# The second attention by pairs of heads: two heads of one tile of rows in a step

## The chip, the cores and the metric

The kernel runs on one core of one Trainium2 chip. The metric is the time on the device in microseconds (us). Before the change three runs took 1123.93 to 1126.78 us, with a median of 1124.1 us.

## The reference

The program is a network of two layers; each has a cross attention and a mixture of experts. The part that matters is the attention of the second layer. `x` has 4 batches of 512 rows and 256 columns, `context` 4 batches of 1024 rows; there are 4 heads of 64 columns.

```
q = layernorm(x) @ Wq                    # 512 x 256 per batch
k, v = split(context @ Wkv)              # 1024 x 256 each
attn = softmax(where(mask, q_h @ k_h^T / 8, -inf))   # per head: 512 x 1024
x = x + concat_h(attn @ v_h) @ Wo
```

The mixture of experts that follows takes `layernorm(x)`, chooses two of eight experts per row, and adds their weighted output. Its bias table `fc2_b` (`b2` in the kernel) is 8 x 256.

## The kernel before

The kernel is written for the engines directly: each engine has its own list of instructions, in an order written out by hand, and semaphores are the only ties between them. There is no planner. `attention1` is the stage of the change. TensorE (PE) multiplies and transposes, ScalarE (ACT) copies the high part of a value out of PSUM and takes exponentials, VectorE (DVE) takes maxima, inversions and the low parts (value minus high part), GpSimd (POOL) normalises the probabilities, takes the context's low parts and prepares the mask, and SyncE (SP) issues the loads. Most products are made of high and low parts, three products for one (`three`, `three_passes`).

The unit of work is one head `h` and one tile `t` of 128 rows: 16 units `u = 4h + t` per batch (`UB`). A unit goes through `scores` (6 products of 64 contracted rows and 512 columns into the buffer `sc[u % 2]`), `maximum` (DVE), `exponentials` (ACT), `invert` (DVE), the scaling on POOL, `turn` (8 transposes through the two buffers `tp`), `high_parts` (ACT), `low_parts` (DVE) and `values` (8 products per unit into `av[h % 2]`). PE's `step(b, more, u)` issues the scores of unit u, the turn of unit u - 3 (`LAG = 3`, so `PB = 4` buffers `prob`) and one half of the values of an earlier pair of tiles. The next batch's key projections `k_proj` (one per buffer `sc`) and query projections `q_proj` (in `av[0]`, the second behind the copies of the first) stand at the end of a batch, beside the last three turns. `begin` follows: scores of units 0, 1 and 2, the value projections `v_proj` (through `tp`) and the output projection `project` of the batch before. When a head is complete, ACT copies half of it (`head_low`) and DVE adds the halves (`head_sum`), in two different steps.

Batches 0 to 2 are one loop body (`Fori`) on every engine, the last stands by itself. In front of `attention1`, `layer_norm_stats` with the tag `n2` is a block of its own: DVE combines the statistics, ACT takes the root. SP's loads are issued after that block: `Wq`, `Wkv`, `Wo`, the whole context of a batch (1 MB, one buffer `ctx_t`), the mask, and in the second batch the biases of the last expert stage. ACT waits for all three weights together (`w_in` of 48). The lines of the profile: L680 is `three_passes` (scores, key, query and value projections), L744 `turn`, L757 `values`, L788 `project`, L685 `turn_x`, L952 `maximum`, L966 `low_parts`, L971 `head_sum`, L853 `exponentials`, L860 `high_parts`, L867 `head_low`, L842 `q_high`, L641 `ctx_low`.

Of the kernel before, what the change touches and what calls it, by code (L numbers as in the profile page):

```python
# [8 lines left out]
BF16 = mybir.dt.bfloat16  # L9
# [8 lines left out]
P = 128  # L18
# [13 lines left out]
LAG = 3  # L32
PB = LAG + 1
# [59 lines left out]
def layer_norm_stats(nc, m, tag, have_bn):  # L93

    with (nc.semaphore(f"{tag}_bn_done") as s_st, nc.semaphore(f"{tag}_stat_step") as s_v,
          nc.semaphore(f"{tag}_sqrt_done") as s_sq, nc.Block() as block):
        @block.vector
        def _(dve):
            if not have_bn:
                for t in range(T):  # L100
                    nc.vector.bn_stats(m.bn[:, t, :], m.x[:, t, :]).then_inc(s_st, 1)
                dve.wait_ge(s_st, T)
            mean_e, m2_e, mean_o, m2_o = (m.bn[:, :, k] for k in (1, 2, 4, 5))
            nc.vector.tensor_tensor(m.mean2[:], mean_e, mean_o, ALU.add).then_inc(s_v, 1)
            nc.vector.tensor_tensor(m.diff[:], mean_e, mean_o, ALU.subtract).then_inc(s_v, 1)
            nc.vector.tensor_tensor(m.m2[:], m2_e, m2_o, ALU.add).then_inc(s_v, 1)
            dve.wait_ge(s_v, 3)
            nc.vector.tensor_scalar(m.mean[:], m.mean2[:], 0.5, None, ALU.mult).then_inc(s_v, 1)
            nc.vector.scalar_tensor_tensor(m.dd[:], m.diff[:], 0.25, m.diff[:], ALU.mult, ALU.mult).then_inc(s_v, 1)
            dve.wait_ge(s_v, 5)  # L110
            nc.vector.scalar_tensor_tensor(m.var[:], m.m2[:], 1.0 / D, m.dd[:], ALU.mult, ALU.add).then_inc(s_v, 1)
            dve.wait_ge(s_sq, 1)
            nc.vector.reciprocal(m.rstd[:], m.std[:]).then_inc(s_v, 1)
# [430 lines left out]
def attention1(nc, m, dram):  # L544
# [5 lines left out]
    with ExitStack() as ctx:  # L550
# [5 lines left out]
        ctx_t = sb("ctx_t", [P, KD, M])  # L556
        ctx_hi, ctx_lo = (sb(f"ctx_{p}", [P, KD, M], F32R) for p in ("hi", "lo"))
        mask = sb("mask", [P, TB, M], U8)
        mfin = sb("mfin", [P, M], BF16)
# [4 lines left out]
        prob = [sb(f"prob{q}", [P, M]) for q in range(PB)]  # L564
        pt_hi, pt_lo = (sb(f"pt_{p}", [P, JC, S], F32R) for p in ("hi", "lo"))
        att_lo = sb("att_lo", [HD, S])
        att_t = sb("att_t", [P, KD, S])
        wq = sb("wq", [P, KD, D])
        wq_hi, wq_lo = (sb(f"wq_{p}", [P, KD, D], F32R) for p in ("hi", "lo"))
        wkv = sb("wkv", [P, KD, 2 * D])  # L570
        wkv_hi, wkv_lo = (sb(f"wkv_{p}", [P, KD, 2 * D], F32R) for p in ("hi", "lo"))
        wo = sb("wo", [P, KD, D])
        UB = H * TB
        nmax = sb("nmax", [P, PB])
        rsum = sb("rsum", [P, PB])
        rinv = sb("rinv", [P, PB])

# [15 lines left out]
        CTX_STEP, TURN_X = 10, (11, 15)  # L593
        NORM_STEP = 5

# [1164 lines left out]
```

## Time and profile before

| | |
|---|---|
| median of three runs | 1124.1 us |
| the profiled execution | 1124.21 us, span 1122.4 us |
| PE busy | 960.4 us (86%) |
| weight loads of PE | 837.5 us (75%) |
| DVE busy | 620.6 us (55%) |
| ACT busy | 506.7 us (45%) |
| POOL busy | 418.8 us (37%) |
| second attention | about 452.5 to 800.8 us of the span |
| mean granted TensorE clock | 0.933 of full |

The span is the time between the first and the last instruction of the profiled execution. An engine's busy time counts its compute instructions alone. A start and a duration of one instruction are given as the trace has them; products on PE are pipelined, so the step from one start to the next is what each costs, and it is shorter than the duration. In brackets behind a row stands how long the engine stood idle before it, and what released it.

### The profile page before, as it was taken

The numbers are of one execution on the slowest core, as the hardware profiler recorded it, in microseconds if no ns is written. First come the engines' busy times: TensorE is split into PE (matmuls) and PEld (weight loads), VectorE is DVE, ScalarE is ACT, GpSimd is POOL, SyncE is SP. The second block draws the span as 40 slices with busy tenths as digits, with TensorE's granted clock in tenths as the row PEclk, the third lists the DMA queues.
The fourth block names the chain that finished last, engine by engine and source line by source line (L and its number), as shares of the span: only waits on it lengthen the run. The fifth ranks groups of instructions, "written<-read, shape, count | busy, mean of one in ns | idle before, by whom it ended". The sixth has DMA issues, their size and how long they took to land. (4 is left out here: it accounts for less than half of the span.)

```text
span 1122.4 us, 20148 instructions
## 1 busy us (share of the span) xinstructions
PE 960.4 (86%) x6248; PEld 837.5 (75%) x6249; DVE 620.6 (55%) x1355; ACT 506.7 (45%) x1052; POOL 418.8 (37%) x344
## 2 busy tenths in 40 slices
PE   0589989885999990389999899899777999999996
PEld 0388879873899980268778778778656999999995
DVE  2365464247455558357567577477585444445443
ACT  1342423133444440257457457456465455545552
POOL 0444325000455540424524425323004555555543
PEclk9999999986899996599999999999968999999998
DMA  5342110045566645310020020000494666666662
GB/s 170 126 140 73 38 38 1 1 126 174 179 230 231 232 155 159 131 59 1 2 75 0 0 75 0 0 24 1 134 305 157 205 215 188 190 211 205 190 185 53
DMA packets 66344, 131.32 MB, mean 117 GB/s; under 512 B 7632, under 2 KB 50000, under 8 KB 61168
## 3 DMA queue, kind: packets, MB, share of 16 engines
q1 hardware_dynamic: 53808, 110.13, 28.6%
q0 software_dynamic: 12480, 20.48, 7.5%
q8 instruction: 30, 0.49, 0.2%
q14 instruction: 26, 0.21, 0.1%
HBM read 108.95 MB, written 21.64 MB: 116 GB/s over the span
## 5 line engine op out<-in xcount | busy, mean ns | idle before, releaser
L1426 PEld LDWEIGHTS d_hps<-d_xg_t,d_xw 128*128 128x128 f32 x1248 | 147.4, 194 | 4.0 <-DVE d_xg_t L1619 2.6
L1426 PE MATMUL d_hps<-d_xg_t,d_xw 128*128 128x128 f32 x1248 | 147.9, 278 | 1.9 <-DVE d_xg_t L1619 1.9
L659 POOL TENSOR_SCALAR c_prob<-c_prob,c_rinv 128x1024 f32<-128x1024 f32 x64 | 71.9, 1123 | 192.6 <-DVE c_rinv L959 191.7
L1337 ACT ACTIVATE x<-d_hps,b 128x128 f32<-128x128 f32 x312 | 89.1, 368 | 120.8 <-PE d_hps L1426 120.8
L1436 PE MATMUL d_yps<-d_w,d_hid_hi 128*128 x312 | 116.8, 407 | 3.5 <-DVE d_hid_lo L1628 3.5
L952 DVE CUSTOM_DVE_ANT_0 c_prob<-c_sc,c_minf 128x1024 f32<-128x1024 f32 x64 | 78.3, 1223 | 52.2 <-PE c_sc L680 51.4
L1263 POOL DMA_INDIRECT out_x<-d_y,d_take_slot x39 | 66.4, 1703 | 108.1 <-DMA out_x<-d_y,d_take_slot 60.0
L860 ACT ACTIVATE c_pt_hi<-c_tp 128x512 fp32r<-128x512 f32 x128 | 70.0, 596 | 68.1 <-PE c_tp L744 67.6
L966 DVE TENSOR_TENSOR c_pt_lo<-c_tp,c_pt_hi 128x512 fp32r<-128x512 f32 x128 | 81.5, 678 | 16.5 <-ACT c_pt_hi L860 16.5
L853 ACT ACTIVATE c_prob<-c_prob,c_nmax 128x1024 f32<-128x1024 f32 x64 | 73.8, 1153 | 36.9 <-DVE c_nmax L952 36.9
L1439 PE MATMUL d_yps<-d_w,d_hid_lo 128*128 x312 | 81.9, 283 | 0.0
L1426 PEld LDWEIGHTS b_hps<-b_xg_t,b_w 128*128 128x128 f32 x624 | 76.7, 195 | 4.7 <-DVE b_xg_t L1616 2.0
L1426 PE MATMUL b_hps<-b_xg_t,b_w 128*128 128x128 f32 x624 | 78.4, 280 | 1.3 <-DVE b_xg_t L1616 1.2
L744 PEld LDWEIGHTS c_tp<-const,c_prob 128*128 128x128 f32 x512 | 55.2, 141 | 24.6 <-issue 19.0
L744 PE MATMUL c_tp<-const,c_prob 128*128 128x128 f32 x512 | 70.7, 280 | 2.3 <-DVE c_pt_lo L966 1.5
L1436 PEld LDWEIGHTS d_yps<-d_w,d_hid_hi 128*128 128x128 f32 x312 | 59.5, 191 | 13.8 <-issue 4.0
L1334 ACT ACTIVATE b_hid<-b_hps 128x256 f32<-128x256 f32 x78 | 30.0, 384 | 77.9 <-PE b_hps L1426 77.9
L1436 PE MATMUL b_yps<-b_w,b_hid_hi 128*128 x156 | 61.4, 416 | 2.1 <-DVE b_hid_lo L1628 2.1
L1246 POOL DMA_INDIRECT d_xg<-rows,d_take_slot x39 | 37.3, 957 | 69.4 <-DVE d_take_slot L1587 57.8
L1246 POOL DMA_INDIRECT b_xg<-rows,b_take_slot x39 | 38.2, 979 | 66.3 <-DVE b_take_slot L1587 54.7
L1439 PEld LDWEIGHTS d_yps<-d_w,d_hid_lo 128*128 128x128 f32 x312 | 59.8, 192 | 1.8
L1646 DVE TENSOR_TENSOR d_yb<-d_yps,b 128x256 f32<-128x256 f32 x39 | 16.6, 425 | 79.7 <-PE d_yps L1436 79.7
(318 smaller groups left out, 2302.8 us busy)
## 6 DMA issues: line engine op xcount, KB each, us to landing
d_xw<-in_w SPq DMA_DIRECT2D x39, 1024.0 KB
b_w<-in_w SPq DMA_DIRECT2D x47, 512.0 KB, 8.5
d_w<-in_w SPq DMA_DIRECT2D x8, 1024.0 KB, 12.1
a_raw<-in_ctx_t SPq DMA_DIRECT2D x4, 1024.0 KB, 5.2
a_raw<-in_ctx SPq DMA_DIRECT2D x4, 1024.0 KB, 5.3
ybuf<-a_zero SPq DMA_DIRECT2D x2, 2048.0 KB, 14.0
b_ysum<-ybuf SPq DMA_DIRECT2D x8, 512.0 KB, 8.7
c_ctx_t<-in_ctx_t SPq DMA_DIRECT2D x4, 1024.0 KB, 6.5
```

Source lines behind the costliest of these rows:

```text
L659: nc.gpsimd.tensor_scalar(prob[w][:], prob[w][:], rinv[:, w:w + 1], 1.0, ALU.mult, ALU.mult).then_inc(s["prob_ready"], 1)
L744: mm = nc.tensor.transpose(tp[half][:, j * P:(j + 1) * P], prob[u % PB][:, at:at + P], ident)
L853: nc.scalar.activation(prob[w][:], prob[w][:], ACT.Exp, scale=-1.0, bias=nmax[:, w:w + 1], accum_out=rsum[:, w:w + 1]).then_inc(s["exp_don ...
L860: nc.scalar.activation(pt_hi[:, half * 4:half * 4 + 4, t * P:(t + 1) * P], tp[half][:].rearrange("p (j i) -> p j i", i=P), ACT.Copy).then_ ...
L952: nc.vector.tensor_tensor_reduce(out=prob[w][:], in0=sc[u % 2][:], in1=minf[:, t, :], scale=-1.0, scalar=BIG, op0=ALU.add, op1=ALU.min, ac ...
L966: nc.vector.tensor_tensor(pt_lo[:, js, t * P:(t + 1) * P], tp[half][:].rearrange("p (j i) -> p j i", i=P), pt_hi[:, js, t * P:(t + 1) * P] ...
L1246: nc.gpsimd.indirect_dma_start(out=xg[n % GATHERS][:], out_offset=None, in_=dram["rows"], in_offset=bass.IndirectOffsetOnAxis(ap=take_slot ...
L1263: nc.gpsimd.indirect_dma_start(out=dram["out"], out_offset=at, in_=y[n % LANES][:], in_offset=None, compute_op=ALU.add).then_inc(scattered ...
L1337: op = nc.scalar.activation(hid[q][:, h * FH + c, :], src[:, c, :], ACT.Gelu_apprx_tanh, bias=b1[:, ds(e, 1), h * FH + c])
L1426: mm = nc.tensor.matmul(hps[j % 2][h][:, c * P:(c + 1) * P], w1[j % WL][:, k, at:at + P], xg_t[j % 2][:, k, :], start=(k == 0), stop=(k == ...
L1436: both = lambda: nc.tensor.matmul(out[:].rearrange("p s d -> p (s d)"), hid_hi[j % 2][:, c, :], w2[:, ds(e, 1), c, :, :].rearrange("p a s ...
L1439: low = lambda: nc.tensor.matmul(out[:, 0, :], hid_lo[j % 2][:, c, :], w2[:, ds(e, 1), c, 0, :].rearrange("p a d -> p (a d)"), start=False ...
```

## The change

The unit of work becomes a pair of heads and one tile of rows: 8 periods `u = 4 hp + t` per batch (`UP`), each with two sides, `unit(b, u, side)`. `scores(b, u)` issues the six products of head 0 of the pair into `sc[0]` and then the six of head 1 into `sc[1]`, behind one wait; only the last product signals. PE's period is scores of u, turn of (u-1, 0), both parts of the values of one pair of tiles (16 products), turn of (u-1, 1). There are now two sets of `pt_hi` and `pt_lo`, one per side.

Key and query projections are made by pair of heads: c = 0 before the batch's first scores, c = 1 in the middle of the batch, each in a `border` in which `k_proj` uses `sc[0]` and `q_proj` `sc[1]`. The turn of x uses `tp` instead of `av`, before the border into the next batch. DVE's and ACT's orders follow; `head_low` and `head_sum` of heads 0 and 1 stand in periods 6 and 7 between the two sides.

The statistics block `n2` is dropped; its chain (`stats_chain`) is the first thing that DVE does inside the stage, and the table for the root is loaded at the end of the first expert stage. SP's loads start with `Wkv`, then the two halves of the context (one each for `ctx_in0` and `ctx_in1`), `Wq`, the mask and `Wo`, with a semaphore for each weight. `Wkv`, `Wq` and the first batch's second context half land in `prob` buffers. The mask is prepared in place, without `mfin`, two tiles late in a batch and two early in the next (`late`, `early`). The table `b2` moves to the last expert stage and is loaded there behind the rows.

```diff
@@ attention1, PE
+                def scores(b, u):
+                    hp, t = divmod(u, TB)
+                    if t == 0:
+                        pe.wait_ge(s["k_lo"], b * KD + hp + 1)
+                        pe.wait_ge(s["q_lo"], b * KD + hp + 1)
                     else:
-                        pe.wait_ge(s["max_done"], b * UB + u - 1)
+                        pe.wait_ge(s["max_done"], unit(b, u, 0))
+                    for side in range(2):
+                        rows = slice(side * HD, (side + 1) * HD)
+                        for half in range(2):
+                            hs = slice(half * 512, (half + 1) * 512)
+                            for n, (qx, kx) in enumerate(three(q_hi, q_lo, k_hi, k_lo)):
+                                mm = nc.tensor.matmul(sc[side][:, hs], qx[rows, hp, ts], kx[rows, hp, hs],
+                                                      start=(n == 0), stop=(n == 2))
+                def border(b, c, last_b, last_u):
+                    pe.wait_ge(s["ctx_lo"], b * KD + KD)
+                    pe.wait_ge(s["max_done"], unit(last_b, last_u, 0) + 1)
+                    k_proj(b, c)
+                    if c == 0:
+                        pe.wait_ge(s["xn_lo"], b * KD + KD)
+                    turn(last_b, last_u, 0)
+                    pe.wait_ge(s["max_done"], unit(last_b, last_u, 1) + 1)
+                    q_proj(b, c)
+                    values(last_b, last_u + 1)
+                    scores(b, 4 * c)
+                    turn(last_b, last_u, 1)
                 def begin(b, before):
+                    if before:
+                        values(b - 1, 9)
+                        values(b - 1, 10)
                     v_proj(b, 0)
                     v_proj(b, 1)
                     scores(b, 1)
                     v_proj(b, 2)
                     v_proj(b, 3)
+                    for side in range(2):
+                        turn(b, 0, side)
+                    scores(b, 2)
+                    for side in range(2):
+                        turn(b, 1, side)
+                        if before:
+                            project(b - 1, side)
                 def batch(b, more):
+                    for u in range(3, UP):
+                        if u == TB:
+                            border(b, 1, b, 3)
+                            continue
+                        scores(b, u)
+                        turn(b, u - 1, 0)
+                        values(b, u)
+                        turn(b, u - 1, 1)
                     if more:
+                        pe.wait_ge(s["xn_ready"], b * TB + TB + TB)
+                        for k in range(KD):
+                            pe.wait_ge(s["pt_lo"], unit(b, UP - 2, 1) * 2 + k + 3)
+                            turn_x(b + 1, k)
+                        border(b + 1, 0, b, UP - 1)
                         begin(b + 1, True)
@@ attention1, DVE
+                def border(b, c, last_b, last_u):
+                    k_low(b, c)
+                    low_parts(last_b, last_u, 0)
+                    q_low(b, c)
+                    maximum(b, 4 * c, 0)
+                    low_parts(last_b, last_u, 1)
+                    maximum(b, 4 * c, 1)
+                    invert(b, 4 * c, 0)
+                    invert(b, 4 * c, 1)
                 def begin(b, before):
                     if before:
+                        head_sum(b - 1, 2)
                     v_low(b, 0)
                     v_low(b, 1)
+                    maximum(b, 1, 0)
+                    if before:
+                        head_sum(b - 1, 3)
+                    maximum(b, 1, 1)
+                    invert(b, 1, 0)
                     v_low(b, 2)
+                    invert(b, 1, 1)
                     v_low(b, 3)
...
                 def batch(b, more):
+                    for u in range(3, UP):
+                        if u == TB:
+                            border(b, 1, b, 3)
+                            continue
+                        for side in range(2):
+                            maximum(b, u, side)
+                            if side:
+                                invert(b, u, 0)
+                            low_parts(b, u - 1, side)
+                            if side == 0 and u in (6, 7):
+                                head_sum(b, u - 6)
+                        invert(b, u, 1)
@@ attention1, ACT
+                    for u in range(3, UP):
...
+                        for side in range(2):
+                            high_parts(b, u - 1, side)
+                            exponentials(b, u, side)
+                            if side == 0 and u in (6, 7):
+                                head_low(b, u - 6)
@@ attention1, SP
+                sp.dma_start(wkv, dram["Wkv"].rearrange("(k p) d -> p k d", p=P)).then_inc(s["wkv_in"], 16)
+                load_ctx(0, 0)
+                load_ctx(0, 1)
+                sp.dma_start(wq, dram["Wq"].rearrange("(k p) d -> p k d", p=P)).then_inc(s["wq_in"], 16)
+                load_mask(0)
+                sp.dma_start(wo[:], dram["Wo"].rearrange("(k p) d -> p k d", p=P)).then_inc(s["wo_in"], 16)
@@ experts, SP, behind the two writes of rows
+                if not first:
+                    sp.dma_start(b2[:], dram["b2"].partition_broadcast(P)).then_inc(s["b2_in"], 16)
@@ build
-            if tag in ("n0", "n2"):
-                layer_norm_stats(nc, m, tag, tag == "n2")
+            if tag == "n0":
+                layer_norm_stats(nc, m, tag)
```

## Rows read from the trace of the kernel before

**Rows 1.** Busy time by stretch: stretch, length, PE, PEld, DVE, ACT, POOL (instructions), clock, DMA.
```profile
452.50:484.00 31.50, 13.23 (x45) 10.17 (x46) 10.09 (x19) 10.44 (x13) 13.43 (x10) 0.65 0.48 162
484.00:801.00 317.00, 301.26 (x1796) 245.26 (x1795) 210.16 (x406) 181.24 (x315) 111.06 (x94) 0.98 0.05 17
```
**Rows 2.** PE's waits in 505 to 780: total us, times, longest.
```profile
PE c_av L680 <- DVE c_att_t L971: 6.8, 3, 2.3
```
**Rows 3.** Order of time on PE, one unit: start us, duration us, engine, line, what.
```profile
505.20 0.49 PE L680 MATMUL c_sc<-c_k_hi,c_q_hi 64*128 64x512 f32 x1
505.53 0.39 PE L680 MATMUL c_sc<-c_k_lo,c_q_hi 64*128 64x512 f32 x1
...
506.46 0.39 PE L680 MATMUL c_sc<-c_k_hi,c_q_lo 64*128 64x512 f32 x1
506.78 1.09 PE L744 MATMUL c_tp<-const,c_prob 128*128 128x128 f32 x8
507.63 1.19 PE L757 MATMUL c_av<-c_pt_lo,c_v 128*128 128x256 f32 x8
508.75 0.50 PE L680 MATMUL c_sc<-c_k_hi,c_q_hi 64*128 64x512 f32 x1
```
**Rows 4.** Order of time: a last score product, its maximum, its exponential.
```profile
510.02 0.39 PE L680 MATMUL c_sc<-c_k_hi,c_q_lo 64*128 64x512 f32 x1
...
510.62 1.23 DVE L952 CUSTOM_DVE_ANT_0 c_prob<-c_sc,c_minf 128x1024 f32<-128x1024 f32 x1 [0.67 <-PE c_sc L680]
...
512.00 1.15 ACT L853 ACTIVATE c_prob<-c_prob,c_nmax 128x1024 f32<-128x1024 f32 x1
```
**Rows 5.** Order of time: a head's copy behind an exponential; the output projection.
```profile
533.86 1.15 ACT L853 ACTIVATE c_prob<-c_prob,c_nmax 128x1024 f32<-128x1024 f32 x1
...
535.13 0.59 ACT L867 ACTIVATE c_att_lo<-c_av 64x512 f32<-64x512 f32 x1
...
568.64 3.72 PE L788 MATMUL c_av<-c_wo,c_att_t 128*128 128x256 f32 x16
```
**Rows 6.** Busy time by stretch, at the first and the second batch border.
```profile
555.00:560.00 5.00, 4.63 (x17) 4.06 (x18) 1.01 (x2) 0.60 (x1) 0.00 (x0) 0.66 0.00 0
635.00:640.00 5.00, 2.90 (x15) 2.44 (x16) 2.27 (x4) 0.60 (x1) 0.00 (x0) 1.00 0.00 0
```
**Rows 7.** The query copies at the first and the third batch border: count, duration ns, starts.
```profile
L842 ACT ACTIVATE c_q_hi<-c_av x2: 597/597/597, 557.4 to 561.0; 128x512 fp32r<-128x512 f32 x2
...
L842 ACT ACTIVATE c_q_hi<-c_av x2: 597/598/598, 720.0 to 723.0; 128x512 fp32r<-128x512 f32 x2
```
**Rows 8.** Order of time in the lead-in.
```profile
454.70 0.38 SPq L607 DMA_DIRECT2D c_wq<-in_Wq  x1
...
464.29 5.09 POOL L641 TENSOR_TENSOR c_ctx_lo<-c_ctx_t,c_ctx_hi 128x1024 fp32r<-128x1024 f32 x2 [39.39 <-ACT c_ctx_hi L830]
...
469.52 0.77 PE L680 MATMUL c_sc<-c_ctx_hi,c_wkv_hi 128*128 128x512 f32 x1 [11.09 <-POOL c_ctx_lo L641]
...
483.80 0.46 PE L680 MATMUL c_sc<-c_k_hi,c_q_hi 64*128 64x512 f32 x1 [1.50 <-DVE c_q_lo L937]
```
**Rows 9.** Order of time at the end of the stage.
```profile
781.78 0.39 PE L680 MATMUL c_sc<-c_k_hi,c_q_lo 64*128 64x512 f32 x1
...
784.43 1.16 PE L744 MATMUL c_tp<-const,c_prob 128*128 128x128 f32 x8 [0.29 <-DVE c_pt_lo L966]
...
785.10 1.14 ACT L860 ACTIVATE c_pt_hi<-c_tp 128x512 fp32r<-128x512 f32 x2
...
786.57 1.16 PE L744 MATMUL c_tp<-const,c_prob 128*128 128x128 f32 x8
...
799.40 1.40 DVE L130 BATCH_NORM_STATS2 bn<-x 128x6 f32<-128x256 f32 x4
```
**Rows 10.** DMA issues in 450 to 485: count, size, median us to landing.
```profile
c_wkv<-in_Wkv SPq DMA_DIRECT2D x1, 512.0 KB, 3.8
```
**Rows 11.** Chain of waits behind the second attention: the first gather.
```profile
844.37 2.97 DMA d_xg<-rows,d_take_slot
```

More of the change, by code:

```diff
@@ L98, in _ @@
         def _(dve):
[L99 to L113, printed above, removed]
+            for t in range(T):
+                nc.vector.bn_stats(m.bn[:, t, :], m.x[:, t, :]).then_inc(s_st, 1)
+            dve.wait_ge(s_st, T)
+            stats_chain(nc, m, dve, s_v, s_sq)
         @block.scalar
@@ L669, in _ @@
                     mask_tile(0, t)
+                early(0, False)
                 with pool.Fori(0, B - 1) as b:
-                    batch(b, True)
-                batch(B - 1, False)
+                    late(b, True)
+                    early(b + 1, True)
+                late(B - 1, False)
             @block.tensor
@@ L783, in project, with values @@
-                def project(b):
-                    pe.wait_ge(s["att_ready"], b * H + H + 1)
-                    for t in range(TB):
+                def values(b, period):
+                    hp, pair, side = value_part(period)
+                    pe.wait_ge(s["pt_lo"], unit(b, hp * TB + pair * 2 + 1, side) * 2 + 4)
+                    if pair == 0:
+                        if hp == 0:
+                            pe.wait_ge(s["x_ready"], b * 2 + 2)
+                        else:
+                            pe.wait_ge(s["att_ready"], b * H + side + 2)
+                    ts = slice(pair * 2 * P, (pair + 1) * 2 * P)
+                    for part in range(2):
+                        for j in range(JC):
+                            mm = nc.tensor.matmul(av[side][:, ts], v2[:, j, hp * 2 + side, :], (pt_hi, pt_lo)[part][side][:, j, ts],
+                                                  start=(part == 0 and j == 0), stop=(part == 1 and j == JC - 1))
+                    if pair:
+                        mm.then_inc(s["av_done"], 1)
@@ L1020, in batch @@
                     if more:
+                        for k in range(KD):
+                            x_low(b + 1, k)
+                        border(b + 1, 0, b, UP - 1)
                         begin(b + 1, True)
                     else:
-                        head_sum(b, H - 1)
-                        add_projection(b)
+                        for side in range(2):
+                            low_parts(b, UP - 1, side)
+                        head_sum(b, 2)
+                        head_sum(b, 3)
@@ L1025, in batch @@
+                        for half in range(2):
+                            add_projection(b, half)
                         new_stats(b)
+                stats_chain(nc, m, dve, s["stat"], s["sqrt_done"])
                 for t in range(TB):
@@ L1319, in _ @@
                 if not first:
[L1320 removed]
+                    act.wait_ge(m.bias_in, 48)
                     act.wait_ge(m.out_ready, 16 * (B + 1))
```

420 lines of the change are left out of this document (199 added, 221 removed).

## The prediction

> **What bounds the kernel now.** I read the busy time by stretch first, then PE's waits, then single stretches in order of time. The change touches the second attention, from 452.5 us to 800.8 (the last batch statistics, 799.40 plus 1.40 [rows 9]). In 484 to 801 us PE is busy 301.3 of 317.0 us at a granted clock of 0.98, VectorE 210.2, ScalarE 181.2, GpSimd 111.1 [rows 1]: the stage is bound by what PE issues in order, plus its waits. The lead-in is the opposite: PE busy 13.2 of 31.5 us at clock 0.65 [rows 1]. In 505 to 780 PE waits 10.4 us in four groups; the largest, 6.8 at three batch borders, is shown [rows 2].
>
> One unit (one head, 128 rows) takes 3.55 us on PE, 505.20 to 508.75 [rows 3]. Its six score products step at 0.231 us ((506.46 - 505.53) / 4), the first step takes 0.33, and 0.32 pass from the last to the transposes; these take 0.85, eight value products of half the columns 1.12, where eight steps of 0.12 would be 0.95 [rows 3]. A round trip from the 128-row form to the 64-row form and back thus costs 0.10 + 0.09 + 0.17 = 0.36 us beyond plain steps. A batch is 16 units (56.9), 24 key products (5.5), 12 query products (2.9), 48 value projections at 0.12 (5.8), the turn of x (0.7), the output projection (3.65 [rows 5]): 75.4 us. From the query copies of one batch to the next stand (720.0 - 557.4) / 2 = 81.3 us [rows 7]; beyond 75.4 that is 3.5 of waits, 1.1 of clock (two of three borders at 1.7, below) and 1.3 of small losses.
>
> **The steady period of the new order.** A period is two heads of one tile: 12 score products, a turn, 16 value products, a turn, with one round trip instead of two. Let 0 be the start of the last score product. PE turns at 0.31, has values at 1.16, the second turn at 3.23, and is ready for scores at 4.25; 12 products take 0.33 + 10 x 0.231 = 2.64. PE alone needs 6.83 to 6.9 us against 2 x 3.55 = 7.1.
> VectorE, in its order: the first maximum starts at 0.60 (510.62 against 510.02) and is complete after 1.23, of which the last 0.08 lie beside its next instruction [rows 4]; two low parts take 1.2. They wait for ScalarE's high parts, which start 0.67 after the transposes [rows 9] and lead them by 0.63, hidden by the maximum. So maximum 0.60, low parts 1.75, second maximum 2.94, complete 4.16, and 0.15 to PE: 4.31. The next tile's scores wait for this second maximum, as both score buffers now belong to one tile. Period 4.31 + 2.64 = 6.95, bound by VectorE by a hair: a gain of 0.15 per pair.
>
> **Where cover is lost** (same clock of 0):
> - Middle border: between the scores of the fifth tile and the next scores stands only one turn. PE is free at 1.16, the second maximum releases it at 4.31: wait 3.15. The query low part costs 0.3 before.
> - Head sums: in tiles 6 and 7 VectorE's head sum stands between the two maxima and waits for ScalarE's copy, behind the exponential. That starts 1.38 after the maximum (512.00 against 510.62 [rows 4]), at 2.05; the copy 1.27 later (533.86, 535.13 [rows 5]), the sum 0.62 after: 3.94. The second maximum starts at 4.54, not 2.94: PE waits 1.65 in tile 6.
> - Turn of x: in tile 7 the same delay puts the low parts of the unit before at 5.77; PE stands from 4.08 to 6.55, and 0.25 between the two halves: 2.7.
> - Begin of a batch: the first transposes wait for all four value low parts. The last stands behind the second inversion of tile 1: second maximum of tile 1 at 2.35 (a head sum of 0.6 before it), exponential 3.77 (behind a value copy) to 5.04, inversion, value copy 0.6, low part 0.68: 6.5. PE, after 24 value projections, is free at 3.17: wait 3.3. In before a unit's scores lay in this gap.
> - The two turns of tile 0 then stand side by side: 2.14 from turn to turn as in 784.43, 786.57 [rows 9], against 0.85 of work; with the second half 1.5.
> Together 12.6 with the 0.3, against 3.5 in before. The work is 75.4 - 8 x 0.36 = 72.5 (72.9 step by step, which I take). A batch costs 72.9 + 12.4 + 1.0 of small losses = 86.3 before any loss of clock, against 81.3 with it.
>
> **Lead-in.** The separate statistics block goes, so SP's loads move from 454.70 [rows 8] to the stage's start, about 452.1, and the key/value weights come first: 512 KB took 3.8 us [rows 10], so they are there at 455.9, and the context halves of the same size 1.3 to 1.6 apart behind them, 457.2 and 458.8. GpSimd's two low parts (5.09 together [rows 8]) run from 458.4 to 463.4: the key projection starts at 463.5, not 469.5. Only 12 key products (5.1 cold) and 6 query products (1.5) stand before the copies: first scores at 472.1 instead of 483.8 [rows 8], 11.7 earlier. Of this, 4.1 us of products only move to the first batch's middle border; they are in that border's count.
>
> **Sum.** First scores 472.1. To the last score product of tile 3, with the begin's waits but no head sums: 27.9. Three batches: 258.9. The last batch to its last score product: 14.2 (with a border's key and query products), 6.95, 6.95, 8.6, small losses 0.4: 37.1. The end, 19.0 in before (781.78 to 800.8 [rows 9]), keeps 48 value products and two late turns: 22.5. End 818.5 against 800.8: +17.7.
> The clock: at the first border PE stood 2.3 us [rows 2] and the grant was 0.66 of full in 555 to 560, between 1.2 and 2.4 GHz, which costs 0.34 x 5 = 1.7; at the second border it stayed 1.00 [rows 6]. The new order has some 11 waits of 2.7 to 3.3. At two falls in three these are 7, each partly inside another wait (0 to 1.7); I take 0.65: +4.5 (ends 0 and 13).
> From one head's last score product to the next head's first no row stands, as two heads are never adjacent. Upper end: the step within one head, 0.231 [rows 3]. Lower end: full overlap of one product, 0.231 x 32 = 7.4 less. I take the nearest row, the step, and keep -7.4 for the range.
> The Trainium skill, "TensorE: Matmul & The Clock Gate", Part 3, says that matmuls on different row groups overlap, with starts some 4 ns apart, yet start strictly in order; no run of before shows it. By it only that one product per pair overlaps, and the sum would be 7 lower.
> Last expert stage: a bias table of 1 MB is now loaded behind the rows in SP's queue, ahead of the first weights. The path runs over VectorE's slots to the gather at 844.37 [rows 11]. 0 if the 1 MB fits into the queue's idle time, 3 (the time of 1 MB at the rate above) if it delays the gather; I take 0.5.
> The mask written in place and the context loads in halves lie beside: the second context low part ends at 2.2 in tile 7, PE needs it at 7.5.
> Total +17.7 + 4.5 + 0.5 = +22.7. The profiled execution took 1124.2 us (span 1122.4), 0.1 above the median, so the sum holds for both: 1124.2 + 22.7 = 1146.9, I say **1147**.
>
> **Rivals.**
> 1. *The border products of the two heads overlap.* For: other rows, another buffer; against: no row. 1147 - 7.4 = 1139.5. Chance 0.22.
> 2. *The clock falls at every wait, or at none.* 1155.5 or 1142.5: the forecast's own spread.
> 3. *The two heads' products run beside one another throughout*, the other side: if the second head's six are taken ahead, a period loses 6 x 0.231 = 1.39, also where VectorE binds, since the scores stand in that chain: 32 x 1.39 = 44, so 1103. It decides from 0.7 per pair. Against: products step in written order [rows 3]. Chance 0.06.
> 4. *The new waits are covered.* If value low parts and second maxima come so early that a batch's waits stay near 6, not 12.4: 1147 - 4 x 6.4 = 1121. For: VectorE is 66% busy. Against: the written order puts just these behind one another. Chance 0.07.
>
> **How the numbers follow.** Forecast 0.65, rivals 1, 3, 4: 0.22, 0.06, 0.07. A measurement tells 0.3%, 3.4 us, from no change. Slower by more: 0.65 + 0.22 = 0.87. Faster: rival 3 and half of rival 4, 0.09; within: the rest, 0.04. The likeliest case's own range is 1142 to 1156. With rival 1 and 1 to 2 us of error per batch, 1131 to 1157.
>
> **What would show it.** PE idle 3.1 us before the scores of the sixth tile, behind VectorE's maximum; 3.3 before a batch's first transposes, behind the value low part; 2.5 before the turn of x; 1.65 before the scores of tile 7; steady periods of 6.95; first scores near 472; query copies of successive batches 86 to 89 us apart; a lower granted clock in the stage. The prediction is wrong if that distance is below 80, if the step between the heads is near 0 (rival 1) or twelve products take far less than 2.6 (rival 3), or if first scores come later than 478.

## The result, and the profile after

The changed kernel took **1139.6 us** (median of four runs, 1136.7 to 1140.6), the kernel before 1125.4 beside it: ratio 1.0117, 95% interval [1.009, 1.0143]. It is slower, by 14 us where 23 were forecast. The profiled execution took 1136.7 us at a mean granted clock of 0.916. Below, "grant" is the granted TensorE clock as a share of full, tiles are counted from 0 as in the code (where the prediction writes "the sixth tile" it is tile 5), and the step from one tile to the next is the time between their first score products.

From run to run the stage begins some 5 us earlier or later, since what lies ahead of it varies. So I measure the second attention within each trace, from the statistics' first sum (`mean<-bn`) to the last batch statistics. In before that is 452.58 to 799.40 [rows 9], 346.8 us.

The changed kernel, order of time: start us, duration us, engine, line, what, and the idle time before with its releaser.

```profile
451.81 0.19 DVE L94 TENSOR_TENSOR mean<-bn 128x16 f32<-128x16 f32 x1 [1.45 <-PEq L1793]
...
460.59 2.79 POOL L650 TENSOR_TENSOR c_ctx_lo<-c_prob,c_ctx_hi 128x1024 fp32r<-128x1024 f32 x1
463.52 0.77 PE L703 MATMUL c_sc<-c_ctx_hi,c_wkv_hi 128*128 128x512 f32 x1 [6.77 <-POOL c_ctx_lo L650]
...
471.31 0.46 PE L753 MATMUL c_sc<-c_k_hi,c_q_hi 64*128 64x512 f32 x1 [1.71 <-DVE c_q_lo L997]
...
810.32 1.41 DVE L133 BATCH_NORM_STATS2 bn<-x 128x6 f32<-128x256 f32 x4
```

The stage takes 810.32 - 451.81 = **358.5 us, 11.7 more**, though its first scores come at 471.31 and not at 483.80 [rows 8]. The stage behind it is 324.7 us in after (1135.0 - 810.3) and 323.0 in before (1122.4 - 799.4); over all the runs below it lies between 320.9 and 326.1, so nothing can be read from that.

Busy time by stretch, the same kernel (columns as in [rows 1]), then PE's waits (total, times, longest) in 471 to 812 us:

```profile
471.30:811.70 340.40, 290.37 (x1814) 249.44 (x1814) 220.96 (x408) 187.12 (x317) 113.62 (x96) 0.91 0.06 18
```

```profile
PE c_sc L753 <- DVE c_nmax L1013: 19.2, 9, 2.9
PE c_tp L766 <- DVE c_v L1003: 9.0, 3, 3.0
PE c_tp L708 <- DVE c_pt_lo L1027: 7.4, 3, 2.7
PE c_tp L766 <- DVE c_pt_lo L1027: 4.4, 8, 1.2
```

Against [rows 1] PE is busy 11 us less, in a longer stretch, at a grant of 0.91 instead of 0.98. The longest waits are those announced: before scores behind the maximum, before the first transposes of a batch behind the value low part, before the turn of x behind the low parts. Each of them in order of time, at the first places:

```profile
511.19 1.09 PE L766 MATMUL c_tp<-const,c_prob 128*128 128x128 f32 x8
515.17 0.79 PE L753 MATMUL c_sc<-c_k_hi,c_q_hi 64*128 64x512 f32 x1 [2.88 <-DVE c_nmax L1013]
...
532.77 0.50 PE L753 MATMUL c_sc<-c_k_hi,c_q_hi 64*128 64x512 f32 x1 [1.89 <-DVE c_nmax L1013]
...
541.50 1.52 PE L708 MATMUL c_tp<-const,c_xn 128*128 128x128 f32 x8 [2.68 <-DVE c_pt_lo L1027]
...
569.56 1.91 PE L766 MATMUL c_tp<-const,c_prob 128*128 128x128 f32 x8 [2.99 <-DVE c_v L1003]
572.03 1.25 PE L766 MATMUL c_tp<-const,c_prob 128*128 128x128 f32 x5 [0.56 <-DVE c_pt_lo L1027]
```

What was not forecast shows in one block of twelve score products. After, order of time on PE:

```profile
561.27 0.50 PE L753 MATMUL c_sc<-c_k_hi,c_q_hi 64*128 64x512 f32 x1
561.61 0.39 PE L753 MATMUL c_sc<-c_k_lo,c_q_hi 64*128 64x512 f32 x1
561.84 0.39 PE L753 MATMUL c_sc<-c_k_hi,c_q_lo 64*128 64x512 f32 x1
561.85 0.61 PE L753 MATMUL c_sc<-c_k_hi,c_q_hi 64*128 64x512 f32 x2
562.19 0.51 PE L753 MATMUL c_sc<-c_k_lo,c_q_hi 64*128 64x512 f32 x2
562.42 0.50 PE L753 MATMUL c_sc<-c_k_hi,c_q_lo 64*128 64x512 f32 x2
562.65 0.39 PE L753 MATMUL c_sc<-c_k_hi,c_q_hi 64*128 64x512 f32 x1
...
563.11 0.39 PE L753 MATMUL c_sc<-c_k_hi,c_q_lo 64*128 64x512 f32 x1
```

From first to last start 1.84 us, where 2.64 were taken (eleven plain steps are 2.54, and the first step takes 0.1 more). Three rows stand for two products each. One chain of six starts at 561.27 and steps on at 0.23; a second starts at 561.85, 0.34 to 562.19 and then at 0.23 to 563.11: its first step is as long as the first step of a head in [rows 3]. So the second head's first product starts beside the third of the first head, and its first three are taken ahead of the first head's last ones. The trace leaves out buffer numbers; that the later chain is the second head rests on these steps, and on the first experiment.

One more piece of work was not in the forecast's account of the waits. In each of the first three batches VectorE normalises rows of the next batch's x ahead of the first maximum of tile 6, and again ahead of that of tile 7. In tile 6 of the first batch, whose last score product starts at 526.00:

```profile
526.36 1.47 DVE L126 TENSOR_SCALAR c_xn<-x,mean,rstd 128x256 f32 x2
...
527.75 1.21 DVE L1013 CUSTOM_DVE_ANT_0 c_prob<-c_sc,c_minf 128x1024 f32<-128x1024 f32 x1
```

The maximum starts 1.75 us behind that product, not 0.60. The step from tile 6 to tile 7 is 8.6 us in these batches and 7.61 in the last, which has no next x.

### The profile page after: what moved, and what is told of

It reads as the page before. It is cut to its first block and busy times, and to the rows that moved or that the text cites. A ratio compares the mean times of both kernels' runs of the same rounds, so it can differ in the third digit from the quotient of the medians.

```text
span 1135.0 us, 20190 instructions
## 1 busy us (share of the span) xinstructions
PE 945.0 (83%) x6248; PEld 838.0 (74%) x6249; DVE 630.0 (56%) x1355; ACT 511.3 (45%) x1053; POOL 419.7 (37%) x344
## 5 line engine op out<-in xcount | busy, mean ns | idle before, releaser
L766 PE MATMUL c_tp<-const,c_prob 128*128 128x128 f32 x512 | 80.1, 306 | 19.2 <-DVE c_v L1003 9.0
L766 PEld LDWEIGHTS c_tp<-const,c_prob 128*128 128x128 f32 x512 | 64.6, 156 | 36.0 <-issue 25.8
L753 PE MATMUL c_sc<-c_k_hi,c_q_hi 64*128 64x512 f32 x128 | 52.8, 485 | 21.5 <-DVE c_nmax L1013 19.2
L1528 PE MATMUL b_yps<-b_w,b_hid_hi 128*128 x156 | 61.4, 415 | 2.1 <-DVE b_hid_lo L1709 2.1
L1729 DVE TENSOR_TENSOR d_yb<-d_yps,d_b 128x256 f32<-128x256 f32 x39 | 16.6, 425 | 80.7 <-PE d_yps L1528 80.7
```

Of the source, the lines that this page charges most:

```text
L766: mm = nc.tensor.transpose(tp[half][:, j * P:(j + 1) * P], prob[(2 * u + side) % 4][:, at:at + P], ident)
L1528: both = lambda: nc.tensor.matmul(out[:].rearrange("p s d -> p (s d)"), hid_hi[j % 2][:, c, :], w2[:, ds(e, 1), c, :, :].rearrange("p a s ...
```

## The experiments

All were timed beside before (medians of 1124.8 to 1125.8). "Stage" is the length defined above, from one execution of each kernel.

| kernel | us, median | ratio to before | stage, us | grant in it |
|---|---|---|---|---|
| before | 1125.4 | | 346.8 | 0.98 |
| after | 1139.6 | 1.0117 [1.009, 1.0143] | 358.5 | 0.91 |
| e1_interleave | 1120.8 | 0.9962 [0.994, 0.9984] | 339.9 | 0.93 |
| e2_filler | 1126.2 | 0.9998 [0.9981, 1.0014] | 345.1 | 0.97 |
| e3_values_first | 1130.8 | 1.0035 [1.0017, 1.0053] | 353.2 | 0.92 |
| e4_headsum_late | 1127.8 | 1.0021 [0.9993, 1.0048] | 346.8 | 0.92 |
| e5_separate | 1199.0 | 1.0655 [1.062, 1.069] | 419.9 | 0.85 |
| e6_late_lead | 1141.1 | 1.0152 [1.0119, 1.0186] | 365.5 | 0.90 |
| e7_three | 1106.2 | 0.9827 [0.9802, 0.9852] | 325.4 | 0.95 |
| e8_three_filler | 1097.7 | 0.9749 [0.9689, 0.9809] | 317.7 | 0.99 |
| e9_separate_filler | 1168.1 | 1.0362 [1.0288, 1.0436] | 385.9 | 0.94 |
| e10_product_ahead | 1142.0 | 1.0168 [1.0118, 1.0218] | 361.0 | 0.92 |
| e11_best | 1098.8 | 0.9771 [0.9715, 0.9826] | 320.4 | 0.97 |
| e12_best_filler | 1094.4 | 0.9712 [0.9687, 0.9737] | 313.0 | 0.99 |

(Grants are from the first scores to the end of the batch statistics.)

### The score products in turn

```diff
-for side in range(2):
-    for half in range(2):
-        for n, (qx, kx) in enumerate(three(q_hi, q_lo, k_hi, k_lo)):
+for half in range(2):
+    for n, (qx, kx) in enumerate(three(q_hi, q_lo, k_hi, k_lo)):
+        for side in range(2):
```

> The changed kernel with the twelve score products of a period issued head by head in turn (first head's product, second head's product, and so on) instead of six and six. In the changed kernel's trace the second head's six products start beside the third of the first head's, so that twelve take 1.84 us from first to last start instead of 2.64. Theory A (products on different rows of the array run beside one another, limited by how far ahead of the running product the queue looks): in turn, all six pairs overlap, first to last start about 1.3 to 1.5, and 32 periods lose 0.4 to 0.6 each, 10 to 18 us less than the changed kernel if VectorE's chain contains the scores; time 1121 to 1130. Theory B (the overlap of three products is a limit of the array's ports): still about 1.84, time 1137 to 1142.

Order of time on PE:

```profile
520.37 0.51 PE L753 MATMUL c_sc<-c_k_hi,c_q_hi 64*128 64x512 f32 x2
520.71 0.40 PE L753 MATMUL c_sc<-c_k_lo,c_q_hi 64*128 64x512 f32 x2
...
521.63 0.39 PE L753 MATMUL c_sc<-c_k_hi,c_q_lo 64*128 64x512 f32 x2
```

All six pairs run side by side, 1.26 us from first to last: the time of one head alone in before [rows 3]. The waits kept their size (c_nmax 19.2 us in 9, c_v 9.0 in 3), and tile 5's step to tile 6, where nothing else changed, is 5.57 us in the first batch, at full grant. The stage lost 18.6 us, and 32 x (1.84 - 1.26) = 18.6. That the two agree to the tenth is chance. Most steps at full grant lose what the block loses: tile 0 to 1 and tile 4 to 5 become 0.53 shorter in every batch. The next tile's scores wait for the second maximum, and this starts behind the last score product, so the block stands in VectorE's chain too. But from tile 6 to 7, where the normalisation of x stands ahead of the maximum, nothing arrives in the second and third batch (8.6 before and after), and from tile 3 to 4 only 0.13 in the last three. Elsewhere the clock gave more: tile 5 to 6 went from 8.99, 9.05 and 7.51 to 5.57, 6.96 and 5.52 in the first, second and last batch.

### Unread products in the three long waits

```diff
+if u == 5: fill(24, av[0][:, 256:512])       # ahead of scores(b, 5)
+fill(20, av[0][:, 256:512])                  # ahead of the turn of x
+if before: pe.wait_ge(s["att_ready"], (b - 1) * H + H + 1)
+fill(16, av[0][:, 256:512])                  # ahead of the first transposes of a batch
```

`fill(n, out)` issues n bf16 products of 256 columns whose result nothing reads. The added wait keeps them from overwriting `av[0]` before the last head sum has read it.

> The changed kernel with products whose result is never read issued into PE's three long waits of a batch: 24 before the scores of the sixth tile, 20 before the turn of x, 16 before the first transposes (256 columns each, about 0.11 us at the full clock, so 2.6, 2.2 and 1.7 us in waits of 3.1, 2.7 and 3.0). Theory A (the waits pull the clock down; the stage's clock of 0.91 against 0.98 is their work): the stage's clock returns to 0.97 or more and the time falls by 10 to 20 us, to 1120 to 1130, with the waits for VectorE still there. Theory B (the clock falls for another reason, as the denser score products, or costs nothing where VectorE binds): the clock stays near 0.91 or the time stays within 4 us of 1139.

Busy time by stretch around the second middle border, first of after, then of this kernel:

```profile
594.00:600.00 6.00, 3.28 (x21) 2.47 (x20) 3.39 (x5) 2.21 (x4) 0.00 (x0) 1.00 0.00 0
600.00:607.00 7.00, 6.76 (x26) 5.71 (x27) 2.69 (x8) 2.82 (x5) 4.32 (x4) 0.53 0.00 0
```

```profile
594.00:600.00 6.00, 5.90 (x47) 4.94 (x46) 3.38 (x7) 2.21 (x4) 0.00 (x0) 1.00 0.00 0
600.00:607.00 7.00, 6.74 (x51) 5.64 (x48) 4.68 (x11) 3.85 (x7) 4.34 (x4) 1.00 0.00 0
```

In after PE is busy 3.28 of the 6 us with the wait in them, and the next 7 us run at 0.53, near 1.2 GHz: tile 5's step to tile 6 takes 9.05 us there. With the wait filled the grant stays at full and the step takes 6.13. This run only adds work and one wait, so what it gives back is clock: 13.4 us by the medians, 13.4 by the stage. A part is still lost; the grant was 0.71 in 571 to 581.

### Value products ahead of the scores at the middle border

```diff
-scores(b, u); turn(b, u - 1, 0); values(b, u); turn(b, u - 1, 1)
+values(b, u); scores(b, u); turn(b, u - 1, 0); turn(b, u - 1, 1)    # u == 5 only
```

> The changed kernel with the 16 value products of the sixth tile's period issued before its scores instead of behind them, once a batch. They fill 2.0 of the wait of 3.1 us there; what they leave behind is a shorter turn-to-turn stretch. Theory A (what binds there is VectorE's chain from maximum to maximum, and the wait costs by the clock that it pulls down): the scores start at the same distance from the ones before, and only the half-rate stretch behind them goes: 1.5 to 3.4 us per batch, 6 to 13 in all, 1127 to 1134. Theory B (the wait costs as idle time of PE): 2 us per batch, 8 in all, and the scores of the next tiles start earlier with the clock as it was.

The long wait is gone, though tile 5's scores start as far behind tile 4's as in after (6.10 to 6.12 us in the first three batches): as idle time the wait cost nothing. What goes is the slow stretch behind it: tile 5 to tile 6 takes 6.14, 6.14, 6.13 and 6.09 us in the four batches (8.99, 9.05, 7.53, 7.51 in after). But the next step, 8.6 in after, is now 9.87 in the first batch (8.01 in the next two), and the border with the turn of x takes 19.7 at two of three places, for 18.7 to 19.2 at the same ones. The stage gains 5.3 us, the median 8.8; the fall of the clock partly moved to the next wait.

### The head's copy and sum at the end of the period

```diff
 exponentials(b, u, side)
-    if side == 0 and u in (6, 7): head_low(b, u - 6)
+if u in (6, 7): head_low(b, u - 6)              # VectorE's head_sum likewise
```

> The changed kernel with ScalarE's copy and VectorE's sum of a complete head, in tiles 6 and 7, moved from between the two maxima to the end of the period. My account: the second maximum no longer waits for copy and sum, 1.6 us earlier in both periods; PE's wait before the scores of tile 7 (1.9) goes to 0.3 or less and the one before the turn of x (2.7) to about 1.1. That is 3.2 us per batch in three batches and 1.6 to 3.2 in the last, 11 to 13 us, and a clock fall less per batch, up to 5: 1122 to 1130. The rival (VectorE's total per period binds, the sum costs its 0.7 wherever it stands): no more than 4 us, 1135 or above.

Tile 6 to tile 7 takes 7.19 us and not 8.60. The turn of x waits 1.1 us at most, for 2.7, and that border takes 16.0, for 18.6 to 19.2. Stage -11.7, median -11.8. So the head sum between two maxima was worth about 1.4 us in tile 6 and, with the clock, 2.6 to 3.2 at the turn of x. A part went back by the clock: tile 2 to tile 3 takes 10.69 us in the second batch and 10.76 in the last, for 7.51 and 8.62, at a grant below 0.7.

### A product of the other form between the heads, and its two controls

```diff
 for side in range(2):
+    if side: nc.tensor.matmul(sc[1][:, 0:64], m.c16[:, 0:P], m.c16[:, 0:64], start=True, stop=True)
```

> The changed kernel, with one small product over all 128 rows (64 columns, into the second head's buffer, overwritten by its first score product) between the first head's six score products and the second's; 32 in the stage. Theory A (the overlap of the two heads is what the prediction missed): the block of 12 goes from 1.84 us back to 2.64 or a little more, with 0.1 to 0.3 for the change of form on top; the last score product is what VectorE's second maximum waits for and, through it, the next scores, so the period grows by the whole of it: 32 x 0.8 to 1.1 = +26 to +35, less a few us of clock that a busier PE gives back: 1160 to 1175 against 1139.6. Rival (the overlap only shortens PE's part where VectorE sets the period): less than +10, below 1150. In between would say that some of the periods are bound elsewhere.

Order of time on PE:

```profile
550.89 0.50 PE L755 MATMUL c_sc<-c_k_hi,c_q_hi 64*128 64x512 f32 x1 [1.55 <-DVE c_nmax L1015]
...
552.16 0.39 PE L755 MATMUL c_sc<-c_k_hi,c_q_lo 64*128 64x512 f32 x1
552.47 0.20 PE L751 MATMUL c_sc<-c 128*128 128x64 bf16 x1
552.61 0.49 PE L755 MATMUL c_sc<-c_k_hi,c_q_hi 64*128 64x512 f32 x1
...
553.87 0.39 PE L755 MATMUL c_sc<-c_k_hi,c_q_lo 64*128 64x512 f32 x1
```

No row stands for two products now, and the block takes 2.98 us. It cost 59 us by the median and 61.4 by the stage, far above both expectations. By the trace two things stand in it: the step from tile 4 to 5 at full grant went from 6.1 to 7.2, which for 32 tiles would be 35 (from tile 6 to 7 it is only 8.74, for 8.60); and the grant of the stage is 0.85, with steps of 11.5 to 11.7 from tile 5 to 6 in all four batches. The next run has both the small product and the three groups of unread products, so that the clock falls less.

> The run with unread products in the three long waits (1126.2), and with the small 128-row product between the two heads' score products, so that their overlap is gone while the clock is held up. Without the fillers the small product cost 59 us, of which the grant's fall (0.85 of 401.7 us against 0.91 of 340.4) can be about half. Theory A: the overlap is worth 7.20 - 6.11 = 1.09 us in a steady period, 32 x 1.09 = +35: 1161, at a granted clock near 0.97; the rest of the 59 was clock. Rival: the separated products cost the clock by themselves also here: 1175 or more, clock 0.90 or less. Rival, the other way: under +25 (below 1151) would say that the overlap is worth less outside steady periods.

1168.1, its runs from 1156.6 to 1169.7, against 1126.2 with fillers alone: 42 us by the medians, 40.9 by the stage, more than the 35 expected and less than the rival's. Steps at full grant are 7.25, for 6.12 in the kernel with fillers alone: 32 x 1.13 = 36, or about 34 with tile 6 of the first three batches taken as it is (8.75, for 8.44, at full grant). So of the 61 us 41 stay with the fillers in, some 34 of them in the steps. The grant is 0.94, for 0.97 with fillers alone, so the rest of the 41 can be clock too; the other 20 went with the clock that the fillers keep up.

```diff
+nc.tensor.matmul(sc[1][:, 0:64], m.c16[:, 0:P], m.c16[:, 0:64], start=True, stop=True)
 for side in range(2):
```

> Control for the small product: the changed kernel with the same 32 products of 64 columns, each ahead of the first head's score products, beside transposes of the same 128-row form, so that nothing separates the heads. Theory A (what costs is the separation): 32 x 0 to 0.13 = 0 to +4, blocks of 12 still 1.84 us, 1139 to 1144. Rival (any 128-row product so near to the scores costs a change of form, or stops the taking ahead): blocks of 2.6 or longer and more than +20.

Order of time on PE:

```profile
552.18 0.19 PE L748 MATMUL c_sc<-c 128*128 128x64 bf16 x1
552.30 0.50 PE L754 MATMUL c_sc<-c_k_hi,c_q_hi 64*128 64x512 f32 x1
...
552.87 0.39 PE L754 MATMUL c_sc<-c_k_hi,c_q_lo 64*128 64x512 f32 x1
552.87 0.61 PE L754 MATMUL c_sc<-c_k_hi,c_q_hi 64*128 64x512 f32 x2
...
554.14 0.39 PE L754 MATMUL c_sc<-c_k_hi,c_q_lo 64*128 64x512 f32 x1
```

The same 32 products in another place: block 1.84 us, three rows of two, 0.12 us from the small product to the next. Stage +2.5, median +2.4. It is the place between the heads that costs, not the product itself. The small product differs from the scores in its rows (128, not 64) and in its type (bf16); which of the two separates the heads was not tested.

### The lead-in undone

```diff
+sp.wait_ge(s["stat"], 7)
 # the order of SP's loads:
-# key/value weights, context halves, query weights, mask, output weights
+# query weights, key/value weights, output weights, context halves, mask
```

> The changed kernel, with the lead-in's two changes undone: SP issues nothing until the statistics chain has ended (some 2.6 us later), and then in the order of before, query weights, key/value weights, output weights, context halves, mask. The new order of products stays. Theory A: the first scores move from 471.3 to 477 to 478, since GpSimd's low parts of the context and with them the key projection stand on the path; nothing later gives it back: +5 to +7, 1145 to 1147. Rival: what is late there is covered further down (the first batch's first border has waits of its own), or the clock gives it back: less than +2.

Order of time:

```profile
452.03 0.19 DVE L94 TENSOR_TENSOR mean<-bn 128x16 f32<-128x16 f32 x1 [1.45 <-PEq L1794]
...
469.43 0.77 PE L704 MATMUL c_sc<-c_ctx_hi,c_wkv_hi 128*128 128x512 f32 x1 [12.45 <-POOL c_ctx_lo L651]
...
477.74 0.47 PE L754 MATMUL c_sc<-c_k_hi,c_q_hi 64*128 64x512 f32 x1 [1.69 <-DVE c_q_lo L998]
```

The first scores come 25.7 us after the statistics' first sum, for 19.5 in after: 6.2 later, and the stage is 7.0 longer. The medians differ by 1.5 only, which is the rival's range; by the two ratios the difference is 4 us, give or take 5. In the profiled execution the stage behind was 320.9 us, the shortest of all, so the time does not exclude the rival. In the trace nothing later in the stage gives the 6 us back. I take the stage's figure for the lead-in; that the kernel's time follows it is not shown.

### Put together

> The changed kernel with three reorderings together: score products of the two heads in turn; value products ahead of the score products in tile 6's period; ScalarE's copy and VectorE's sum of a finished head moved to the end of tiles 6's and 7's periods. Each alone gave -18.7, -8.8 and -11.8 us against 1139.6. If they are worth what they are alone: 1139.6 - 39.3 = 1100. Rival (they free the same time: with periods shorter on PE, VectorE binds more of them, and the order of values no longer matters): 1106 to 1113. Above 1118 would say that two of the three are the same gain.

(The diffs of the first, third and fourth experiments, in one kernel.) They gave 33.4 us of median, where the sum of the three is 39.3, and 33.1 of stage, where it is 35.6; 1106.2 is the low end of the rival's range. The wait before scores is down to 7.7 us in 12 (19.2 in 9), but the one before transposes, behind the low parts, is up:

```profile
PE c_tp L766 <- DVE c_pt_lo L1030: 11.9, 16, 1.6
PE c_tp L766 <- DVE c_v L1006: 9.0, 3, 3.0
PE c_sc L753 <- DVE c_nmax L1016: 7.7, 12, 1.0
PE c_tp L708 <- DVE c_pt_lo L1030: 3.4, 3, 1.1
```

Most of the gain adds up; a part goes back to VectorE.

```diff
+if u == 5: fill(12, av[1][:, 256:512])       # between values(b, 5) and scores(b, 5)
+fill(16, av[0][:, 256:512])                  # ahead of the first transposes of a batch, with the wait above
```

> As the one before it, with unread products in two of the waits that are left: 12 in the middle border's wait and 16 at the begin of a batch, 7 places in all. Theory (the half-rate stretches begin in waits of about 3 us in a row): a granted clock of the stage nearer to 0.97, and 5 to 9 us below the run before it. Rival (after the reorderings the clock falls on many short waits behind VectorE, not on these): within 2 us of it.

Stage -7.7, median -8.5 (its runs from 1089.5 to 1103.0), grant 0.99: the two long waits left were still where the clock fell.

```diff
 # ScalarE, at the begin of a batch
-exponentials(b, 1, 1); v_high(b, 3)
+v_high(b, 3); exponentials(b, 1, 1)
 # VectorE
-invert(b, 1, 0); v_low(b, 2); invert(b, 1, 1); v_low(b, 3)
+v_low(b, 2); v_low(b, 3); invert(b, 1, 0); invert(b, 1, 1)
 # TensorE
-fill(16, av[0][:, 256:512])
+fill(6, av[0][:, 256:512])
```

> The three reorderings with fillers (1097.7), and at the begin of a batch ScalarE's copy of the last value part ahead of tile 1's second exponential and VectorE's two value low parts ahead of the two inversions; the filler there is 6 instead of 16. Theory: PE's wait for the value low part at the begin (3.0, three times, and as much in the first batch) shrinks to about 1.3, and what is put behind (the inversions of tile 1) has until after the scores of tile 2: 4 x 1.5 = -6, 1092. Rival: the later inversions come through GpSimd to tile 1's transposes, and the wait only moves there: within 2 us of 1097.7.

No gain: 1098.8, stage +2.7, of which one border with the turn of x took 3.8 (19.74, for 15.91). Tile 1 to tile 2 took 9.71 us at the first border, for 10.96, but 10.42 and 10.43 at the others. Busy time by stretch at the first and the second:

```profile
556.00:561.00 5.00, 4.58 (x38) 3.80 (x34) 4.49 (x8) 3.16 (x6) 0.47 (x1) 1.00 0.00 0
636.00:641.00 5.00, 4.28 (x22) 3.32 (x23) 2.64 (x4) 1.62 (x3) 3.09 (x3) 0.66 0.32 100
```

The fewer fillers left a wait of 1.1 us open, and at two of three borders the grant fell. It seemed that the order was right and the clock hid it, which the last run tested:

```diff
-fill(6, av[0][:, 256:512])
+fill(14, av[0][:, 256:512])
```

> The run before it (1098.8; value low parts ahead of the inversions) with 14 instead of 6 unread products at the begin of a batch, which now just fill the wait of 1.1 us that was left there. In the run before it the way from tile 1's to tile 2's scores took 9.71 us at the first border, at full grant, and 10.42 at the two later ones, where the grant was 0.66 in the 5 us around it; with the fillers of 16 and the inversions first it took 10.96. Theory (the reordering is worth its 1.25 us per batch, and what it lost was clock): 9.7 at all three, grant 1.00 there, stage 5 us below 317.7: 1091 to 1094. Rival (fillers ahead of the value low part delay the transposes, or the clock falls elsewhere instead): 9.7 plus 0.5 or more, and 1097 to 1100.

9.73, 9.72 and 9.72 us at the three borders, 0.99 in the stage, 313.0 us: 4.7 below the 317.7 of the run with 16 fillers, which is what these steps give: 3 x 1.24, and 1.0 in the first batch (10.25, for 11.26). (The last step gained 1.5 more, and the end of the stage lost 1.3 again.) That the order is worth 4.7 us rests on the traces; by the medians the two kernels differ by 3.3, within the scatter of their runs. At **1094.4 us** this kernel has the lowest median, 2.9% below before (interval 2.6 to 3.1) and 45 us below the change as made.

## Why the prediction was right and where it was wrong

The direction was right, and 1139.6 lies in the range of 1131 to 1157. Both are luck in part. The time is outside the likeliest case's own 1142 to 1156, and two terms of the sum missed by 25.6 and some 17 us, in opposite directions. With the overlap of the heads as measured and the clock as forecast the sum would have given 1146.9 - 25.6 = 1121.3, no slower than before; the kernel is slower because the clock cost far more than forecast.

**Right.** First scores at 471.31 (472.1 forecast), key projection at 463.52 (463.5). The lead-in's worth by the stage: 7.0 us in its undoing, against 11.7 - 4.1 = 7.6. The waits: middle border 2.88 (3.15), turn of x 2.68 (2.7), begin 2.99 (3.3). From the last score product of tile 4, 510.88, to the next scores, 515.17, pass 4.29 us; the chain over the second maximum gave 4.31. The work and waits of a batch at full grant, in sum: adding up the shortest step between each two neighbouring tiles in after and the kernel with fillers (9.89, 11.52, 7.53, 13.06, 6.10, 6.12, 8.43, 17.06) gives 79.7 us, where 86.3 less eight overlaps of 0.80 is 79.9. The bias table cost at most little: from the last batch statistics' end to the first gather are 44.5 us (856.26 - 811.73), for 43.6 in before [rows 9, 11].

**Right in the number alone, and one small miss.** The wait before tile 7 is 1.89 (1.65), but the step is made up otherwise: tile 6's would be 8.6 less 0.8 of overlap, 7.8, and is 8.43 at the least. The forecast's account of tile 6 left out the normalisation of x ahead of the maximum; in the last batch, without it, the step is 7.61. Cheaper steps elsewhere (tile 3 to 4: 13.06, for 13.4) make up for it in the sum of a batch. The second turn of a batch waits 0.56 at the first border, where 1.5 were forecast: that one is missed. And the query copies of successive batches are 85.8 us apart in after, for 86 to 89:

```profile
L883 ACT ACTIVATE c_q_hi<-c_sc x7: 598/599/600, 507.1 to 764.4; 128x512 fp32r<-128x512 f32 x7
```

(764.4 - 507.1 over three batches.) In this distance the two misses cancel: 79.7 at full grant, and the rest clock.

**Wrong: "From one head's last score product to the next head's first ... I take the nearest row, the step, and keep -7.4".** Nothing was taken off for overlap, and the lower bound was one product per pair. The runs show 0.80 us per block, 3.5 steps: 32 x 0.80 = 25.6 us, of which up to 2 may not reach the time, in tile 6 of three batches. Full overlap of one product was no bound; the bound was six, which stood only in the third rival. That rival named the mechanism; the overlap passed its threshold of 0.7 per pair, and its price of 1.39 came only when the products were written in turn (1.26 us a block). It got a chance of 0.06, with the argument that products step in written order [rows 3]. Those rows are of one head alone, one set of array rows, and could not speak against it. The Trainium skill, "TensorE: Matmul & The Clock Gate", Part 3, by which matmuls start and end strictly in order, was a second reason; here the second head's chain starts at 561.85 while the first head's steps on to 562.54 (two in the row at 562.42), so the measurement decides against it for this form.

**Wrong: "At two falls in three these are 7 ...; I take 0.65: +4.5 (ends 0 and 13)".** By the steps between tiles of after against the shortest ones above, the clock cost 21.7 us: 8.6 at the four middle borders, 7.3 around the four begins (the first batch, which has less to do there, is compared with 11.26 and 6.07), 5.3 at the three turns of x. The last 0.5 are from tile 6 to tile 7, where the grant was near full, and may be no clock. It fell at all eleven places and not at seven, at 1.9 us each. The price was mis-sized twice over: cut to 0.65 for falls "partly inside another wait", and taken as 1.7 at most from a border of before [rows 6]. In after the half rate lasts through a whole period, 9.05 us instead of 6.12 at its dearest. The kernel with fillers got 13.4 us of it back. That is above the forecast's upper end of 13 and shows the term without any subtraction of mine.

**The count.** Forecast for the stage +22.2 (17.7 + 4.5). Less 25.6, plus 21.7 - 4.5 = 17.2, that is +13.8; measured +11.7. Of the -2.1 left about 1 lies in the last batch: from tile 3's last score product to the last of all pass 34.3 us, 1.4 of them clock, where 37.1 less four overlaps is 33.9. The rest is not traced to a place.

**The rivals.** The first (one product per pair, 1139.5) gives the measured time to 0.1 us and is nevertheless false: no block shows an overlap of one product. A time alone would have confirmed it; the block's 1.84 us refutes it. The second, on the clock, had a spread of 1142.5 to 1155.5 and was too narrow. The fourth, covered waits, is false: the waits behind VectorE shown above add up to 40 us, 10 a batch, where the rival wanted 6.

## What to carry to other kernels

Work of two heads on different rows of the array, each into its own buffer, is worth writing in turn, product by product: six and six, 0.80 us of it overlapped here, in turn all of it (1.38), and with a product on all 128 rows between them none. Ask for each wait that a change adds not only its length but what the clock does behind it; here eleven waits of about 3 us cost some 21 us more by the clock, and filling three kinds of them with unread products returned 13. When a reordering gives nothing, read the grant at its place before dropping it: the begin's order gave 4.7 us only after the small wait it left had been filled. And list everything that stands in an engine's order ahead of the instruction you price: one normalisation of 1.5 us took up most of what shorter blocks would have given in tile 6.

## What the runs showed of the hardware

- Products on 64 rows with 512 columns step at 0.23 us within a head; those of two heads on different rows start together. Written one head after the other, the second starts beside the third of the first, in every block of after at full grant (1.80 to 1.89 us). Why beside the third, and not earlier, no run here tells.
- A single bf16 product on all 128 rows between them stops it: 2.98 us for the same twelve. Ahead of the first head the same product leaves 1.84.
- The grant fell towards 1.2 GHz behind each of the changed kernel's long waits (2.7 to 3.0 us), while in before, with waits of up to 2.3 us [rows 2], it fell at two of three borders: 0.66 in 555 to 560, 1.00 in 635 to 640 [rows 6], and 0.70 in 715 to 720. In e11 it fell with a wait of 1.1 us (636 to 641, 0.66), and not at the same place one batch earlier (556 to 561, 1.00). What tells these apart stays open.
- With the heads separated by the small product the grant was lower (0.85, for 0.91), though PE was busy 353.7 of 401.7 us and not 290.4 of 340.4; not explained.
